# Combine stage of a gated MoE block: first rows loaded in four parts, second rows added by TensorE in PSUM

## The chip, the cores and the metric

The kernel runs on one core of a Trainium2 chip. The metric is the device time of one execution in microseconds; the runs are compared by their median. The engines of a core are named as the profile names them: PE (TensorE's matmuls) and PEld (its weight loads), DVE (VectorE), ACT (ScalarE), POOL (GpSimd) and SP (SyncE, which only issues transfers here). Each has its own queue and takes its instructions in order; they meet through semaphores.

## The reference

8192 tokens of 128 numbers go through a gated cross-attention block and then a gated mixture of experts. Only the end of the second block matters here:

```python
moe = jnp.zeros_like(x)
for e in range(E):                                   # 8 experts, 2 of them per token
    moe = moe + combine[..., e:e + 1] * _expert_ffn(x, w1[e], b1[e], gate[e], w2[e], b2[e])
shared = _expert_ffn(x, sw1, sb1, sgate, sw2, sb2) * jax.nn.sigmoid(shared_weight)
y = moe + shared
mu = jnp.mean(y, axis=-1, keepdims=True)
var = jnp.var(y, axis=-1, keepdims=True)
return (y - mu) * jax.lax.rsqrt(var + LN_EPS) * ln_g + ln_b     # then x + tanh(g_ffn) * this
```

The shared expert has a hidden layer of 256 with a gelu. Every token has two rows of expert results, one for each of its two experts, and a weight for each.

## The kernel before

Three stages follow each other: attention, experts (which leaves the two rows of each token in a DRAM tensor, `results`), and `combine`, which is the stage that the change touches. `combine` starts at 707.7 us of the profiled execution.

`combine` goes through the tokens in 8 groups (`NGR`) of 8 tiles (`GT`) of 128 tokens. A group is two quarters of 4 tiles (`QT`), 512 tokens. The shared expert of the first 4 quarters (`EARLY`), so of groups 0 and 1, was computed in an earlier stage and lies in `xn2T`; that of quarters 4 to 15 is computed here.

- SP loads the two rows of each token of a group into `yin` (L1429), one transfer for the first rows and one for the second, two groups deep. A load waits until the sums of the group two before are complete.
- TensorE computes for each quarter the hidden layer (`hidden`, L1441: two products of 128x128 with 128x512, one for each half of the hidden units) and the output (`shared`, L1450: eight products of 128x128, two adding up for each tile), into one of four PSUM banks. Each float32 product shows in the trace as two matmul records. Its queue is hidden(4), then for each quarter q: hidden(q+1), shared(q).
- ScalarE applies the gelu to the hidden layer (`gelu`, L1577, two instructions per quarter), multiplies second rows by their weight into `second` (`weigh`, L1555, eight per group), scales and shifts the sums by their statistics into `normed` (`scale`, L1563, eight per group), and issues the store of a finished group (`store`, L1569).
- VectorE does for each tile first row x weight + shared expert (`share`, L1472) into `acc`; then once per group adds `second` (`add_second`, L1480); takes the statistics (`stats`, L1485); makes mean and reciprocal deviation of them in 14 small steps (`norm`, L1499 to L1514), which stand between the shares of the next group; and, two groups later, multiplies by `ln_g` and adds the residual (`finish`, L1523 and L1527).

The order on each engine is written out by hand. On ScalarE it is gelu(4), gelu(5), weigh(0), weigh(1), and then for each group g the gelus of quarters 2g+6 and 2g+7, scale(g), store(g-1), weigh(g+2). A gelu waits for its hidden layer and for the shared output that last read its half of `hs`; scale(g) waits for the last step of norm(g); finish(g) waits for scale(g). `acc_step` counts VectorE's shares and adds, `weighed` ScalarE's weighed tiles, `sy_done` TensorE's finished quarters.

Of the kernel before, what the change touches and what calls it, by code (L numbers as in the profile page):

```python
# [26 lines left out]
P = 128  # L27
D = 128
H = 16
# [7 lines left out]
QT = 4  # L37
# [4 lines left out]
EARLY = 4  # L42
# [8 lines left out]
C_ID = 0  # L51
# [1329 lines left out]
def combine(nc, a, NT, results, out, m):  # L1381
# [3 lines left out]
    GT = 2 * QT  # L1385
    GW = GT * D
    H = GT // 2
    NGR = NT // GT
    TOK = NT * P
    SC = FS // P  # L1390
    x_all, xn2T, weight, ln_row = m.x_all, m.xn2T, m.weight, m.ln_row
    sw1, sw2, scols, banks = m.sw1, m.sw2, m.scols, m.banks
    out_rows = out.rearrange("b s d -> (b s) d")
    with ExitStack() as ctx:
        sb, sem = tools(nc, ctx)
        yin = sb("yin", [P, 2, 2, GT, D])
        second = sb("second", [P, 2, GT, D])
# [8 lines left out]
        hs = sb("hs", [P, 2, SC, QW])  # L1406
# [5 lines left out]
            sem("c_" + n) for n in ("weighed", "acc_step", "stat_step", "n_step", "scaled", "res_step"))  # L1412
        stored = [sem(f"stored{i}") for i in range(2)]
        N_STEPS = 14
        A_STEPS = GT + 1

        block = ctx.enter_context(nc.Block())

# [4 lines left out]
        @block.sync  # L1423
        def _(sp):
            def load(g):
                if g >= 2:
                    sp.wait_ge(acc_step, (g - 1) * A_STEPS)
                for k in range(2):
                    sp.dma_start(yin[:, g % 2, k], results[g * GW + k * TOK:g * GW + k * TOK + GW, :]  # L1429
                                 .rearrange("(t p) d -> p t d", p=P)).then_inc(y_in[g % 2], 16)  # L1430

            for g in range(NGR):
                load(g)

        @block.tensor
        def _(pe):
            def hidden(q):
                for c in range(SC):
                    if q >= EARLY + 2:
                        pe.wait_ge(sh_gelued, (q - EARLY - 2) * SC + c + 1)  # L1440
                    pe.matmul(sh_ps[q % 2][c][:, :], sw1[:, c * P:(c + 1) * P], xn2T[:, q * QW:(q + 1) * QW],  # L1441
                              start=True, stop=True).then_inc(sh_done, 1)

            def shared(q):
                pe.wait_ge(sh_gelued, (q - EARLY) * SC + SC)
                if q >= EARLY + 4:
                    pe.wait_ge(acc_step, (q - 4) // 2 * A_STEPS + (q % 2 + 1) * QT)
                for t in range(QT):
                    for c in range(SC):
                        last = pe.matmul(sy_ps[q % 4][:, t * D:(t + 1) * D], hs[:, q % 2, c, t * P:(t + 1) * P],  # L1450
                                         sw2[:, c, :], start=(c == 0), stop=(c == SC - 1))
                last.then_inc(sy_done, 1)

            hidden(EARLY)
            for q in range(EARLY, NGR * 2):
                if q + 1 < NGR * 2:
                    hidden(q + 1)
                shared(q)

        @block.vector  # L1460
        def _(ve):
            def share(g, t):

                if t == 0:
                    ve.wait_ge(y_in[g % 2], (g // 2) * 32 + 32)
                    if g >= 3:
                        ve.wait_ge(scaled, (g - 2) * GT)
                q = g * 2 + t // QT
                kept = xn2T[:, (g * GT + t) * D:(g * GT + t + 1) * D]
                if q >= EARLY and t % QT == 0:  # L1470
                    ve.wait_ge(sy_done, q - EARLY + 1)
                ve.scalar_tensor_tensor(out=acc[:, g % 3, t, :], in0=yin[:, g % 2, 0, t, :],  # L1472
                                        scalar=weight[:, g * GT + t, 0:1],
                                        in1=kept if q < EARLY else sy_ps[q % 4][:, t % QT * D:(t % QT + 1) * D],
                                        op0=ALU.mult, op1=ALU.add).then_inc(acc_step, 1)

            def add_second(g):
                ve.wait_ge(weighed, g * GT + GT)
                ve.wait_ge(acc_step, g * A_STEPS + GT)
                ve.tensor_tensor(acc[:, g % 3], acc[:, g % 3], second[:, g % 2], ALU.add).then_inc(acc_step, 1)  # L1480

            def stats(g, t):
                if t == 0:
                    ve.wait_ge(acc_step, g * A_STEPS + A_STEPS)
                ve.bn_stats(st[:, g % 2, t, :], acc[:, g % 3, t, :]).then_inc(stat_step, 1)  # L1485

            def norm(i, g):

                par = g % 2
                v, aa, bb = tmp[:, 0], tmp[:, 1], tmp[:, 2]  # L1490
                rs, sh = rr[:, par, 0], rr[:, par, 1]
                if g + i > 0:
                    ve.wait_ge(n_step, g * N_STEPS + i)
                if i == 0:
                    if g >= 2:
                        ve.wait_ge(scaled, (g - 1) * GT)
                    ve.wait_ge(stat_step, g * GT + GT)
                    for t in range(GT):
                        ins = ve.bn_aggr(mv[:, t, :], st[:, par, t, :])  # L1499
                elif i == 1:  # L1500
                    ins = ve.tensor_scalar(v, mv[:, :, 1], EPS, None, ALU.add)  # L1501

                elif i == 2:
                    ins = ve.tensor_scalar(tmi[:, :], v.bitcast(I32), 1, None, ALU.logical_shift_right)  # L1504
                elif i == 3:
                    ins = ve.tensor_scalar(rs.bitcast(I32), tmi[:, :], -1.0, RSQRT_MAGIC, ALU.mult, ALU.add)  # L1506
                elif i in (4, 7, 10):
                    ins = ve.tensor_tensor(aa, rs, rs, ALU.mult)  # L1508
                elif i in (5, 8, 11):
                    ins = ve.scalar_tensor_tensor(out=bb, in0=aa, scalar=-0.5, in1=v, op0=ALU.mult, op1=ALU.mult)  # L1510
                elif i in (6, 9, 12):
                    ins = ve.scalar_tensor_tensor(out=rs, in0=bb, scalar=1.5, in1=rs, op0=ALU.add, op1=ALU.mult)  # L1512
                else:
                    ins = ve.scalar_tensor_tensor(out=sh, in0=mv[:, :, 0], scalar=-1.0, in1=rs, op0=ALU.mult,  # L1514
                                                  op1=ALU.mult)
                ins.then_inc(n_step, 1)

            def finish(g):
                for i, (lo, hi) in enumerate(parts(g)):
                    ve.wait_ge(scaled, g * GT + hi)  # L1520
                    if g >= 2 and i == 0:
                        ve.wait_ge(stored[g % 2], (g // 2) * 16)
                    ve.tensor_tensor(res[:, g % 2, lo:hi], normed[:, g % 2, lo:hi],  # L1523
                                     ln_row[:, 0, :].unsqueeze(1).broadcast_to([P, hi - lo, D]),
                                     ALU.mult).then_inc(res_step, 1)
                    ve.wait_ge(res_step, g * 2 + 2 * i + 1)
                    ve.tensor_tensor(res[:, g % 2, lo:hi], res[:, g % 2, lo:hi],  # L1527
                                     x_all[:, (g * GT + lo) * D:(g * GT + hi) * D].rearrange("p (t d) -> p t d", d=D),
                                     ALU.add).then_inc(res_step, 1)

            BEHIND = ((0, 1), (2, 3), (4, 5), (6, 7), (8, 9), (10, 11), (12,), (13,))
            for g in range(NGR):
                for t in range(GT):
                    share(g, t)
                    if g >= 1:
                        for i in BEHIND[t]:
                            norm(i, g - 1)
                add_second(g)
                if g >= 2:
                    finish(g - 2)  # L1540
                for t in range(GT):
                    stats(g, t)
            for i in range(N_STEPS):
                norm(i, NGR - 1)
            finish(NGR - 2)
            finish(NGR - 1)

        @block.scalar
        def _(ac):
            def weigh(g):  # L1550
                ac.wait_ge(y_in[g % 2], (g // 2) * 32 + 32)
                if g >= 2:
                    ac.wait_ge(acc_step, (g - 1) * A_STEPS)
                for t in range(GT):
                    ac.activation(second[:, g % 2, t, :], yin[:, g % 2, 1, t, :], ACT.Copy,  # L1555
                                  scale=weight[:, g * GT + t, 1:2]).then_inc(weighed, 1)

# [24 lines left out]
            weigh(0)  # L1582
            weigh(1)
            for g in range(NGR):
                if g * 2 + EARLY + 2 < NGR * 2:
                    gelu(g * 2 + EARLY + 2)
                    gelu(g * 2 + EARLY + 3)
                scale(g)
                if g >= 1:
                    store(g - 1)  # L1590
                if g + 2 < NGR:
                    weigh(g + 2)
            store(NGR - 1)
            for i in range(2):
                ac.wait_ge(stored[i], 8 * NGR + 16 * i)
# [46 lines left out]
```

## Time and profile before

| | us |
|---|---|
| median of 3 runs | 797.1 |
| lowest, highest | 795.46, 798.14 |
| the profiled execution, its own time | 798.8 |
| its span in the profile | 796.9 |

Over the whole span PE is busy 87% of the time, DVE 78%, ACT 66%, POOL 35%. These are averages over three stages with different limits; the stage in question is the last 89 us, 707.7 to 796.9. The rows shown further down are of that stage. They come from four views: the busy time of each engine in stretches that one chooses (with the granted clock of TensorE, 1.00 for 2.4 GHz and 0.50 for 1.2 GHz), the timeline of one engine (with the idle time before an instruction and what ended it), the chain of waits, and the page. In a timeline, successive rows overlap a little, since an engine starts an instruction before the last one's result is out: what an instruction occupies is the time from its start to the next one's.

### The profile page before, as it was taken

The page shows a single profiled execution, that of the slowest core. Times are in us where ns is not written, and L with a number is a line of the kernel's source. Part 1 is how long each engine was busy: PE and PEld are TensorE (multiplying, and loading weights), DVE is VectorE, ACT ScalarE, POOL GpSimd, SP SyncE. Part 2 cuts the span into 40 slices and gives each one's busy share as a digit, 9 for nine tenths or more (in the row PEclk, how much of TensorE's full clock was granted, in tenths as well). Part 3 has the DMA queues.
Part 4 walks back from the last instruction along what each step waited for, and adds up shares of the span by engine and source line. Part 5 has one row for each costly group of instructions (what it writes and reads, how often), then busy time and mean ns, then how long its engine had stood idle before and what let it go on. Part 6 is the DMA issues. An engine that isn't in the chain of part 4 may idle for free. (4 is left out here: it accounts for less than half of the span.)

```text
span 796.9 us, 25062 instructions
## 1 busy us (share of the span) xinstructions
PE 689.5 (87%) x8074; PEld 540.1 (68%) x8075; DVE 620.2 (78%) x2328; ACT 523.0 (66%) x1117; POOL 277.0 (35%) x293
## 2 busy tenths in 40 slices
PE   1799999999999999999952788999999999967920
PEld 0366666666666666766641588999999999945620
DVE  5488889898998989988783678666666666629998
ACT  1477887888888778887631455666666666628873
POOL 5000022333323223333356335556555565620000
PEclk9999999999999999999975899999999999989975
DMA  4111122333222232311112922222222222244652
GB/s 128 39 42 31 34 67 63 81 86 85 56 61 76 67 102 81 85 38 36 39 49 76 273 57 67 74 76 76 80 76 73 79 76 80 76 124 135 170 145 80
DMA packets 74960, 64.59 MB, mean 81 GB/s; under 512 B 8320, under 2 KB 62848, under 8 KB 74624
## 3 DMA queue, kind: packets, MB, share of 16 engines
q1 hardware_dynamic: 53360, 32.96, 16.4%
q0 software_dynamic: 8448, 17.45, 6.9%
q10 hardware_dynamic: 13072, 13.12, 5.3%
q8 instruction: 49, 0.80, 0.4%
q14 instruction: 31, 0.25, 0.1%
HBM read 36.22 MB, written 23.09 MB: 74 GB/s over the span
## 5 line engine op out<-in xcount | busy, mean ns | idle before, releaser
L179 POOL DMA_INDIRECT expert_lists<-xn,slots x128 | 124.6, 973 | 307.1 <-PE pair L420 210.5
L1251 ACT ACTIVATE hT<-pair,b1g_c,gate_c 128x256 f32<-128x256 f32 x272 | 138.2, 562 | 93.7 <-PE pair L79 93.7
L1376 POOL DMA_INDIRECT expert_results<-y,dest x136 | 141.3, 1039 | 117.2 <-DVE y L1353 96.2
L1190 PE MATMUL pair<-w,hT 128*128 x1088 | 132.6, 275 | 0.0
L1190 PEld LDWEIGHTS pair<-w,hT 128*128 128x128 f32 x1088 | 126.8, 192 | 0.0
L892 ACT ACTIVATE PT<-pair 128x512 f32<-128x512 f32 x128 | 75.5, 591 | 32.8 <-PE pair L433 32.8
L576 DVE TENSOR_REDUCE mx<-pair 128x16 f32<-128x1024 f32 x64 | 77.9, 1217 | 15.4 <-PE pair L403 14.3
L77 PE MATMUL pair<-rT,w_now 128*128 128x256 f32 x276 | 83.6, 303 | 2.9 <-DVE rT L71 2.9
L1324 DVE CAST w_now<-w 128x1024 fp32r x71 | 50.6, 713 | 37.4 <-issue 37.4
L79 PE MATMUL pair<-rT,w_now 128*128 128x256 f32 x276 | 78.1, 283 | 0.0
L78 PE MATMUL pair<-rT,w_now 128*128 128x256 f32 x276 | 78.0, 283 | 0.0
L918 ACT ACTIVATE prob<-pair 128x1024 f32<-128x1024 f32 x64 | 65.7, 1026 | 18.3 <-PE pair L420 17.7
L398 PE MATMUL pair<-kbd,qg 64*64 64x256 f32 x1024 | 71.8, 397 | 0.0
L433 PE MATMUL pair<-cst,prob 128*128 128x128 f32 x512 | 69.9, 279 | 0.0
L592 DVE RECIPROCAL rsum<-pair 128x128 f32<-128x128 f32 x64 | 60.9, 952 | 0.5 <-PE pair L449 0.5
L433 PEld LDWEIGHTS pair<-cst,prob 128*128 128x128 f32 x512 | 54.9, 141 | 5.8
L77 PEld LDWEIGHTS pair<-rT,w_now 128*128 128x128 f32 x276 | 52.7, 191 | 4.4 <-issue 3.8
L69 DVE CAST rT<-pair 128x256 fp32r<-128x256 f32 x70 | 29.6, 423 | 30.2 <-PE pair L1168 30.2
L78 PEld LDWEIGHTS pair<-rT,w_now 128*128 128x128 f32 x276 | 52.9, 192 | 0.0
L79 PEld LDWEIGHTS pair<-rT,w_now 128*128 128x128 f32 x276 | 52.8, 191 | 0.0
L403 PE MATMUL pair<-key_r,mask_hl 128*128 128x512 f32 x128 | 47.8, 455 | 0.0
L603 DVE SCALAR_TENSOR_TENSOR x_all<-pair,gates,x_all 128x128 f32<-128x128 f32 x64 | 22.4, 351 | 31.1 <-PE pair L457 31.1
(182 smaller groups left out, 1418.2 us busy)
## 6 DMA issues: line engine op xcount, KB each, us to landing
rows<-expert_lists SPq DMA_DIRECT2D x70, 130.0 KB, 2.2
yin<-expert_results SPq DMA_DIRECT2D x16, 512.0 KB, 5.5
x_all<-in_x SPq DMA_DIRECT2D x16, 256.0 KB, 4.4
cT<-in_ctx_T SPq DMA_DIRECT2D x16, 256.0 KB, 2.8
pad_k<-in_mask_BxS_ik SPq DMA_DIRECT2D x16, 256.0 KB, 4.3
xn2T<-x2T ACTq DMA_DIRECT2D x16, 256.0 KB, 2.3
w<-in_w ACTq DMA_DIRECT2D x4, 1024.0 KB, 12.2
out<-res ACTq DMA_DIRECT2D x7, 512.0 KB, 4.9
```

Of the source, the lines that this page charges most:

```text
L77: pe.matmul(out, ah, bh, start=True, stop=False)
L78: pe.matmul(out, ah, bl, start=False, stop=False)
L79: return pe.matmul(out, al, bh, start=False, stop=True)
L179: po.indirect_dma_start(lists[:, :], bass.IndirectOffsetOnAxis(ap=m.slots[:, par, t, k:k + 1], axis=0), m.xn2[:, par, t, :], None).then_in ...
L398: pe.matmul(ps[S * b:S * b + S, at:at + 256], qg[rows, par, s, u * P + S * b:u * P + S * b + S], kbd[rows, par, 2 * u + b].rearrange("p j ...
L433: t = pe.transpose(pt_ps[h][:, i * P:(i + 1) * P], prob[:, u % 2, p * P:(p + 1) * P], ident)
L576: ve.tensor_reduce(mx[:, u % 2, :], sc_ps[u % 2][:, :].rearrange("p (h k) -> p h k", k=S), X, ALU.max, negate=True).then_inc(maxed, 1)
L892: ac.activation(PT[:, u % 2, h * 512:(h + 1) * 512], pt_ps[h][:, :], ACT.Copy).then_inc(PT_ready, 1)
L918: ac.activation(prob[:, (u - 1) % 2, :], sc_ps[(u - 1) % 2][:, :], ACT.Exp).then_inc(exped, 1)
L1190: last = pe.matmul(y_ps[par][:, h * D:(h + 1) * D], hT[:, par, c, h * P:(h + 1) * P], w2[:, bass.ds(e, 1), c, :].rearrange("p a d -> p (a ...
L1251: ac.activation(hT[:, par, c, :], h_ps[par][c // 2][:, (c % 2) * SL:(c % 2 + 1) * SL], ACT.Gelu, bias=b1g_c[:, c, bass.ds(e, 1)], scale=ga ...
L1376: po.indirect_dma_start(results[:, :], bass.IndirectOffsetOnAxis(ap=dest[:, par, h, :], axis=0), y[:, par, h, :], None).then_inc(sent[par] ...
```

## The change

The first group's rows are loaded in four parts instead of two transfers: first and second rows of the first four tiles, then of the last four, each with a semaphore of its own (`first_in`). VectorE's shares and ScalarE's `weigh` of group 0 wait for the parts.

From group 2 on (`FROM`), VectorE's `add_second` is gone. TensorE adds the weighed second rows instead: after the eight products of a quarter it waits for the four weighed tiles of that quarter and multiplies them by the identity (`C_ID` in `cst`) onto the same PSUM bank. `start` is now set on the first product of a bank alone, and `sy_done` is counted by the new product. VectorE's shares read the bank as before.

ScalarE's `weigh(g+2)` moves from the end of a round to its start, ahead of the gelus. From group 4 on it waits for `sy_done` (the product that last read its half of `second`), and a load waits for `weighed` beside the shares.

```diff
+        FROM = EARLY // 2
+        first_in = [[sem(f"first_in{i}{k}") for k in range(2)] for i in range(2)]
+        def acc_steps(g):
+            return g * GT + min(g, FROM)
+        def rows_loaded(eng, g, k, t):
+            if g == 0:
+                if t % H == 0:
+                    eng.wait_ge(first_in[t // H][k], 16)
+            elif t == 0:
+                eng.wait_ge(y_in[g % 2], ((g - 2 + g % 2) // 2) * 32 + 32)
...
                 if g >= 2:
-                    sp.wait_ge(acc_step, (g - 1) * A_STEPS)
+                    sp.wait_ge(acc_step, acc_steps(g - 1))
+                    sp.wait_ge(weighed, (g - 1) * GT)
...
+            for i in range(2):
+                for k in range(2):
+                    at = i * H * P + k * TOK
+                    sp.dma_start(yin[:, 0, k, i * H:(i + 1) * H], results[at:at + H * P, :]
+                                 .rearrange("(t p) d -> p t d", p=P)).then_inc(first_in[i][k], 16)
+            for g in range(1, NGR):
                 load(g)
...
                     for c in range(SC):
-                        last = pe.matmul(sy_ps[q % 4][:, t * D:(t + 1) * D], hs[:, q % 2, c, t * P:(t + 1) * P],
-                                         sw2[:, c, :], start=(c == 0), stop=(c == SC - 1))
-                last.then_inc(sy_done, 1)
+                        pe.matmul(sy_ps[q % 4][:, t * D:(t + 1) * D], hs[:, q % 2, c, t * P:(t + 1) * P],
+                                  sw2[:, c, :], start=(t + c == 0), stop=False, skip_group_check=True)
+                pe.wait_ge(weighed, (q + 1) * QT)
+                pe.matmul(sy_ps[q % 4][:, :], m.cst[:, C_ID:C_ID + P],
+                          second[:, q // 2 % 2, q % 2 * QT:(q % 2 + 1) * QT].rearrange("p t d -> p (t d)"),
+                          start=False, stop=True, skip_group_check=True).then_inc(sy_done, 1)
...
-                add_second(g)
+                if g < FROM:
+                    add_second(g)
...
             def weigh(g):
-                ac.wait_ge(y_in[g % 2], (g // 2) * 32 + 32)
-                if g >= 2:
-                    ac.wait_ge(acc_step, (g - 1) * A_STEPS)
+                if 2 <= g < FROM + 2:
+                    ac.wait_ge(acc_step, acc_steps(g - 1))
+                elif g >= 2:
+                    ac.wait_ge(sy_done, (g - 1) * 2 - EARLY)
                 for t in range(GT):
+                    rows_loaded(ac, g, 1, t)
...
             for g in range(NGR):
+                if g + 2 < NGR:
+                    weigh(g + 2)
                 if g * 2 + EARLY + 2 < NGR * 2:
                     gelu(g * 2 + EARLY + 2)
                     gelu(g * 2 + EARLY + 3)
                 scale(g)
                 if g >= 1:
                     store(g - 1)
-                if g + 2 < NGR:
-                    weigh(g + 2)
```

What this does to the queues shows at two places. First TensorE, from the start of the stage (`xn2T,sw` are the hidden layers, two for a quarter, `sw,hs` the shared outputs). Before:

```order
L1441 MATMUL pair<-xn2T,sw 128x512 x4
L1450 MATMUL pair<-sw,hs 128x128 x8
L1441 MATMUL pair<-xn2T,sw 128x512 x2
L1450 MATMUL pair<-sw,hs 128x128 x8
L1441 MATMUL pair<-xn2T,sw 128x512 x2
```

And after, in the same place:

```order
L1460 MATMUL pair<-xn2T,sw 128x512 x4
L1469 MATMUL pair<-sw,hs 128x128 x8
L1472 MATMUL pair<-second,cst 128x512
L1460 MATMUL pair<-xn2T,sw 128x512 x2
L1469 MATMUL pair<-sw,hs 128x128 x8
L1472 MATMUL pair<-second,cst 128x512
L1460 MATMUL pair<-xn2T,sw 128x512 x2
```

A product that reads `second` now stands between the shared output of a quarter and the hidden layer of the quarter two further on.

Second ScalarE, from the start of the stage (`hs` are the gelus, `second` is `weigh`, `normed` is `scale`, the transfer is `store`). Before:

```order
L1577 ACTIVATE hs<-pair,scols 128x512 x4
L1555 ACTIVATE second<-yin,weight 128x128 x16
L1577 ACTIVATE hs<-pair,scols 128x512 x4
L1563 ACTIVATE normed<-acc,rr 128x128 x8
L1555 ACTIVATE second<-yin,weight 128x128 x8
L1577 ACTIVATE hs<-pair,scols 128x512 x4
L1563 ACTIVATE normed<-acc,rr 128x128 x8
L1569 DMA out<-res 128x8x128
```

And after, in the same place:

```order
L1601 ACTIVATE hs<-pair,scols 128x512 x4
L1579 ACTIVATE second<-yin,weight 128x128 x24
L1601 ACTIVATE hs<-pair,scols 128x512 x4
L1587 ACTIVATE normed<-acc,rr 128x128 x8
L1579 ACTIVATE second<-yin,weight 128x128 x8
L1601 ACTIVATE hs<-pair,scols 128x512 x4
L1587 ACTIVATE normed<-acc,rr 128x128 x8
L1593 DMA out<-res 128x8x128
```

The third group's `weigh` has joined the first two (24 instead of 16), and the last of each later round now stands ahead of that round's gelus; from there on each `weigh` is of one group later than at the same place before.

## Rows read from the trace of the kernel before

**Rows 1.** Busy time in stretches of one round: its length, then by engine.

```profile
core 0: us, PE busy (x) PEld busy (x) DVE busy (x) ACT busy (x) POOL busy (x), PEclk, DMA share, GB/s
737.82:747.37 9.55, 9.55 (x59) 7.16 (x58) 9.28 (x41) 8.40 (x22) 0.00 (x0) 1.00 0.59 165
...
766.46:776.01 9.55, 0.00 (x0) 0.00 (x0) 9.28 (x41) 5.63 (x18) 0.00 (x0) 0.71 0.38 108
```

**Rows 2.** Timeline of VectorE, end of one round: start, duration, instruction, idle before.

```profile
751.64 0.16 DVE L1514 SCALAR_TENSOR_TENSOR rr<-mv,rr 128x8 f32<-128x8 f32 x1
751.83 1.23 DVE L1480 TENSOR_TENSOR acc<-acc,second 128x1024 f32<-128x1024 f32 x1
752.97 1.22 DVE L1523 TENSOR_TENSOR res<-normed,ln_row 128x1024 f32<-128x1024 f32 x1
...
755.37 1.63 DVE L1485 BATCH_NORM_STATS2 st<-acc 128x6 f32<-128x128 f32 x8
756.92 0.33 DVE L1472 SCALAR_TENSOR_TENSOR acc<-yin,weight,pair 128x128 f32<-128x128 f32 x1
```

**Rows 3.** Timeline of ScalarE, second and third rounds of the stage.

```profile
729.72 1.26 ACT L1555 ACTIVATE second<-yin,weight 128x128 f32<-128x128 f32 x4
730.88 2.76 ACT L1577 ACTIVATE hs<-pair,scols 128x512 f32<-128x512 f32 x4
733.53 3.19 ACT L1563 ACTIVATE normed<-acc,rr 128x128 f32<-128x128 f32 x8
736.38 0.41 ACTq L1569 DMA_DIRECT2D out<-res  x1
736.90 2.44 ACT L1555 ACTIVATE second<-yin,weight 128x128 f32<-128x128 f32 x8 [0.18 <-issue]
...
742.29 3.19 ACT L1563 ACTIVATE normed<-acc,rr 128x128 f32<-128x128 f32 x8 [0.19 <-DVE rr L1514]
```

**Rows 4.** Timeline of TensorE, from 732 us to its last work.

```profile
732.36 3.31 PE L1450 MATMUL pair<-sw,hs 128*128 128x128 f32 x16 [2.26 <-ACT hs L1577]
735.47 2.31 PE L1441 MATMUL pair<-xn2T,sw 128*128 128x512 f32 x4
...
739.40 1.88 PE L1441 MATMUL pair<-xn2T,sw 128*128 128x512 f32 x4
741.12 1.95 PE L1450 MATMUL pair<-sw,hs 128*128 128x128 f32 x16
742.90 1.88 PE L1441 MATMUL pair<-xn2T,sw 128*128 128x512 f32 x4
...
750.27 2.05 PE L1450 MATMUL pair<-sw,hs 128*128 128x128 f32 x16 [1.98 <-ACT hs L1577]
...
759.79 5.47 PE L1450 MATMUL pair<-sw,hs 128*128 128x128 f32 x32 [2.25 <-ACT hs L1577]
```

**Rows 5.** Busy time and granted clock in stretches behind TensorE's waits.

```profile
733.00:736.00 3.00, 3.00 (x14) 2.80 (x14) 2.97 (x3) 3.00 (x8) 0.00 (x0) 0.50 0.17 51
737.00:740.00 3.00, 3.00 (x20) 2.33 (x19) 2.90 (x22) 3.00 (x10) 0.00 (x0) 1.00 1.14 317
...
760.30:763.60 3.30, 3.30 (x17) 3.30 (x17) 3.24 (x9) 2.99 (x8) 0.00 (x0) 0.50 0.00 0
```

**Rows 6.** Start of the stage: timelines of ScalarE and VectorE, and the page's load row.

```profile
712.91 1.64 ACT L1577 ACTIVATE hs<-pair,scols 128x512 f32<-128x512 f32 x2 [0.61 <-PE pair L1441]
715.66 2.45 ACT L1555 ACTIVATE second<-yin,weight 128x128 f32<-128x128 f32 x8 [1.11 <-DMA yin<-expert_results]
...
718.14 1.23 DVE L1480 TENSOR_TENSOR acc<-acc,second 128x1024 f32<-128x1024 f32 x1 [0.29 <-ACT second L1555]
...
yin<-expert_results SPq DMA_DIRECT2D x16, 512.0 KB, 5.5
```

**Rows 7.** Timeline of VectorE: first share of the last group, VectorE's last instruction.

```profile
776.01 0.33 DVE L1472 SCALAR_TENSOR_TENSOR acc<-yin,weight,pair 128x128 f32<-128x128 f32 x1
...
793.57 0.69 DVE L1527 TENSOR_TENSOR res<-res,x_all 128x512 f32<-128x512 f32 x1
```

More of the change, by code:

```diff
@@ L1414, in combine @@
         N_STEPS = 14
-        A_STEPS = GT + 1
+        FROM = EARLY // 2
[8 more added lines that the diff above has]
+                eng.wait_ge(y_in[g % 2], ((g - 2 + g % 2) // 2) * 32 + 32)
         block = ctx.enter_context(nc.Block())
@@ L1430, in load @@
                                  .rearrange("(t p) d -> p t d", p=P)).then_inc(y_in[g % 2], 16)
-            for g in range(NGR):
+            for i in range(2):
[4 more added lines that the diff above has]
+            for g in range(1, NGR):
                 load(g)
@@ L1446, in shared @@
                 if q >= EARLY + 4:
-                    pe.wait_ge(acc_step, (q - 4) // 2 * A_STEPS + (q % 2 + 1) * QT)
+                    pe.wait_ge(acc_step, acc_steps((q - 4) // 2) + (q % 2 + 1) * QT)
                 for t in range(QT):
                     for c in range(SC):
-                        last = pe.matmul(sy_ps[q % 4][:, t * D:(t + 1) * D], hs[:, q % 2, c, t * P:(t + 1) * P],
-                                         sw2[:, c, :], start=(c == 0), stop=(c == SC - 1))
-                last.then_inc(sy_done, 1)
+                        pe.matmul(sy_ps[q % 4][:, t * D:(t + 1) * D], hs[:, q % 2, c, t * P:(t + 1) * P],
[4 more added lines that the diff above has]
+                          start=False, stop=True, skip_group_check=True).then_inc(sy_done, 1)
             hidden(EARLY)
@@ L1462, in share @@
             def share(g, t):
[L1464 to L1467, printed above, removed]
+                rows_loaded(ve, g, 0, t)
+                if t == 0 and g >= 3:
+                    ve.wait_ge(scaled, (g - 2) * GT)
                 q = g * 2 + t // QT
@@ L1478, in add_second @@
                 ve.wait_ge(weighed, g * GT + GT)
-                ve.wait_ge(acc_step, g * A_STEPS + GT)
+                ve.wait_ge(acc_step, acc_steps(g) + GT)
                 ve.tensor_tensor(acc[:, g % 3], acc[:, g % 3], second[:, g % 2], ALU.add).then_inc(acc_step, 1)
@@ L1483, in stats @@
                 if t == 0:
-                    ve.wait_ge(acc_step, g * A_STEPS + A_STEPS)
+                    ve.wait_ge(acc_step, acc_steps(g + 1))
                 ve.bn_stats(st[:, g % 2, t, :], acc[:, g % 3, t, :]).then_inc(stat_step, 1)
```

## The prediction

> **What bounds the kernel now.** I looked only at the last stage, since the change touches nothing before 707.7 us. Four rounds in its middle, one for each group of 1024 tokens, last 9.55 us each, and VectorE is busy 9.28 us of every one, whether TensorE works 9.55 us in it or not at all [rows 1]. So VectorE sets the pace, ScalarE has about 1.2 us to spare in a round with gelus, and the reader should notice that TensorE's and ScalarE's work is *ahead* of VectorE's: that lead is what the change spends. Inside a round VectorE's order is: eight shares with the norm steps between them, the add of the second rows at L1480, the two passes of `finish`, eight `bn_stats` [rows 2]. The add starts at 751.83 and the next pass at 752.97, so it occupies 1.14 us of a round [rows 2].
>
> **What is removed.** Six of the eight adds go (groups 2 to 7): 6 x 1.14 = 6.8 us off VectorE. Taken alone, and with everything else still in time, a round would be 8.4 us.
>
> **What is added on TensorE.** Twelve products of the identity with 128x512 of `second`, one for each quarter of 512 tokens. The trace has no such product, but it has the same shape in the same type: L1441, whose two matmuls run from 739.40 to the next work at 741.12 [rows 4], so 0.86 us each at the full clock (12 x 0.86 = 10.3 us in all). Adding onto a bank that already holds a sum costs nothing extra in the rows I have: half of L1450's matmuls do so, and 16 records of it take 1.78 us from start to start [rows 4]. The bounds are 0.86 us and, at the lower clock, about twice that; I take 0.86 and count the clock apart.
>
> **What is moved, and the wait that it makes.** This is the term that decides. The new product waits for `weighed`, four tiles of ScalarE's `weigh` of *that* group, and it stands in TensorE's queue ahead of the hidden layer of the next quarter but one. ScalarE's gelu waits for that hidden layer. And ScalarE's own queue now has `weigh(g+2)`, the four gelus of quarters 2g+6 and 2g+7, `scale(g)`, `store(g-1)`, then `weigh(g+3)`. So the next `weigh` can't start until ScalarE has got through its gelus, and the gelus can't start until TensorE has had the previous `weigh`. TensorE can no longer run ahead. (That `weigh` also waits for the product that last read its half of `second` costs nothing: it was done a round before.) Followed from the start of one `weigh` to the start of the next, a round is then a single chain:
>
> - four tiles of `weigh`: 1.26 us [rows 3], with 0.05 for the handing over: 1.31
> - first identity product, 0.86; hidden layer of quarter 2g+6, 1.72; shared output of quarter 2g+5, 1.78; second identity product, 0.86 [rows 4]
> - hidden layer of quarter 2g+7 to its last result, 1.88 [rows 4]
> - handing over and the last gelu, 0.71: four gelus take 2.76 us with the tail of the last (0.1), so 0.66 each [rows 3]
> - `scale(g)`, the issue of the store, and on to the next `weigh`: 733.53 to 736.90, 3.37 [rows 3]
>
> The sum is 12.5 us against VectorE's 8.4 us. VectorE isn't the bound any more: it waits at the first pass of `finish(g)`, which needs `scale(g)`. In the kernel before, that scale was done a whole round early (`scale` starts at 742.29, and the pass that needs it is that of 752.97 [rows 2, 3]), so nothing waited.
>
> **The clock.** In such a round TensorE works 0.86 + 1.72 + 1.78 + 0.86 + 1.72 us of the chain and 1.78 us beside it (the shared output of quarter 2g+6, which needs only the first pair of gelus). That leaves 12.5 - 8.7 = 3.8 us in which it waits. In the trace, waits of 2.25 and 2.26 us are followed by a granted clock of 0.50, that is 1.2 GHz, and one of 1.98 us by work at the full rate [rows 4, 5]. A wait of 3.8 us in every round should bring the lower clock into every round. Its price in the rows: 16 matmuls in 3.31 instead of 1.95 us and the four after them in 2.31 instead of 1.88, together 1.79; or 32 in 5.47 instead of 1.78 + 1.95, which is 1.74 [rows 4]. Bounds per round are therefore 0 and 1.8. I take 1.4, under both rows, because with a longer wait part of the low stretch can pass before TensorE has anything to do. A round is then 13.9 us.
>
> **The first rows in four parts.** ScalarE's first `weigh` waited for the load until 715.66, but its gelus end only at 712.91 + 1.64 = 714.55 [rows 6]. With halves landing earlier it can start there, 1.1 us sooner, and no more than that, however early the first part lands. VectorE's first add, which waited for that `weigh` [rows 6], moves from 718.14 to 717.05 and ends at 718.3. That lets the load of group 2 go; from issue to landing takes 5.5 us in the median [rows 6], and two issues before the second is out about 0.4, so `weigh(2)` starts at 724.2. The load is issued four times instead of twice; SP has nothing else to do there. The later loads wait for the shares alone and for `weighed`, and go out earlier than a 13.9 us round needs them: nothing.
>
> **The sum.** Rounds with gelus are g = 0 to 4, five of them, from `weigh(2)` to `weigh(7)`: 724.2 + 5 x 13.9 = 793.7. At about that moment `scale(4)` has ended and VectorE goes into `finish(4)` and its statistics: 752.97 to 756.92 is 3.95 us [rows 2], so the shares of group 7 start near 797.5 (the first identity product of that group is done about then, and the second before its four shares come up). In the kernel before, from the first share of group 7 to VectorE's end it was 776.01 to 794.26, 18.25 us [rows 7]; without one add 17.1. VectorE ends at 797.5 + 17.1 = 814.6 instead of 794.26: **20.4 us later**. The store behind it doesn't change. The profiled execution took 798.8 us (span 796.9), 1.7 over the median of the runs, 797.1; it would become 819.2, and the median 797.1 + 20.4 = **817.5 us**.
>
> **Rivals.**
> *The clock stays up.* If TensorE's waits do not bring the lower clock, a round is 12.5 us and 5 x 1.4 = 7.0 us go: 810.5. For it: a wait of 1.98 us did no harm [rows 4]. Against it: mine are nearly twice as long.
> *Low clock through more of the round.* The two rows give 1.8 per round: 819.5. If the product were also dearer than L1441, by a third of a microsecond for each of two a round, 3 more: 823.
> *Faster.* VectorE stays the bound. Then the 6.8 us of adds and the 1.1 us at the start come off: 789.2. This happens only where the chain over ScalarE and TensorE closes in less than VectorE's 8.4 us. The point from which it decides: with a round R, VectorE ends at 724.2 + 5R + 3.8 + 17.1, which equals 794.26 at R = 9.8. My chain is 12.5 without any clock loss, so 2.7 us of rows would have to be wrong, or TensorE would have to get at hidden layers past a waiting product. Busy shares speak for it, the order of the queues against it.
> The Trainium skill's page Perfetto Trace Analysis, section Identifying the Most-Contended Engine, says to find the engine with the highest occupancy and to improve that one first. By that rule the change would gain, about 8 us; the trace agrees that VectorE has the highest occupancy in this stage, and what it can't show is a chain that the change itself makes.
> *It doesn't do what it says*, or gain and wait cancel: R near 9.8, 797. Only if `weigh` found its way well ahead of the gelus, which its place in the queue forbids.
>
> **How the numbers follow.** Chances: the forecast with the lower clock 0.70, clock stays up 0.16, more low clock or a dearer product 0.08, faster 0.04, no change 0.02. The range reaches from just under the full-clock case to the dear one: 809 to 823. A difference of 0.3% (2.4 us) is about what a measurement of this kernel can tell from no change. Slower by more than that: 0.94; within: 0.02; faster: 0.04.
>
> **What would show it.** In the profile after: rounds near 14 us from one `weigh` to the next; VectorE idle some 4 to 5 us in each, most of it before L1523's pass and ended by ScalarE's `normed`, a little before the fifth share, ended by TensorE; TensorE idle 3 to 4 us in each before the first identity product, ended by ScalarE's `second`; gelus waiting for L1441 twice a round; granted clock of 0.50 for a part of each round; `weigh(2)` at 724. I am wrong if rounds are near 8.4 us with VectorE busy throughout; and wrong on size if the identity product takes much over 0.86 us at the full clock or if the clock stays at 1.00.

## The result and the profile after

The changed kernel is slower: 820.1 us in the median against 798.4 us of the kernel before in the same comparisons, a ratio of 1.0273 with a 95% interval of 1.0250 to 1.0296. That is 21.7 us. The forecast was 20.4 us and 817.5.

The profiled execution has a span of 821.2 us, and its own time of 823.3 lies above the median. The stage starts at 708.82 in it (the first hidden layer), 1.1 us later than before, for reasons that lie ahead of the stage.

What each engine was busy with, in three rounds from one `weigh` to the next (stretch, its length, then busy time by engine, granted clock):

```profile
core 0: us, PE busy (x) PEld busy (x) DVE busy (x) ACT busy (x) POOL busy (x), PEclk, DMA share, GB/s
740.75:754.75 14.00, 10.69 (x44) 6.52 (x44) 8.24 (x39) 8.51 (x21) 0.00 (x0) 0.88 0.24 63
754.75:768.68 13.93, 10.60 (x44) 6.58 (x44) 8.24 (x39) 8.53 (x22) 0.00 (x0) 0.88 0.38 112
768.68:782.47 13.79, 10.46 (x44) 6.56 (x44) 8.24 (x39) 8.52 (x22) 0.00 (x0) 0.88 0.40 118
```

Beside [rows 1] two things stand out. VectorE's work in a round fell from 9.28 to 8.24 us, which is what the change was to bring, and the round grew from 9.55 to 14 us all the same. And no engine fills it any more: the busiest, TensorE, waits for over 3 us of it. Where every engine waits in every round, the time goes by a chain over several of them. The chain of waits of the kernel after, over one round (start, length, what it was), shows which:

```profile
754.47 0.39 ACT normed L1587
754.85 1.18 ACT second L1579 x4
756.03 0.04 issue
756.07 2.08 PE pair L1472 x2
758.15 2.38 PE pair L1460 x4
760.52 1.78 PE pair L1469 x16
762.31 0.86 PE pair L1472 x2
763.17 0.87 PE pair L1460 x2
...
764.13 0.78 ACT hs L1601
...
765.99 2.78 ACT normed L1587 x7
768.77 0.29 ACT second L1579
```

It starts and ends on ScalarE's `second` (`weigh`) and goes over TensorE's identity product (L1472), hidden layer (L1460), shared output (L1469), second identity product, half a hidden layer, then a gelu (`hs`) and the scale (`normed`). VectorE isn't on it. The same on TensorE's timeline, which answers to [rows 4]:

```profile
756.07 2.08 PE L1472 MATMUL pair<-second,cst 128*128 128x512 f32 x2 [3.32 <-ACT second L1579]
757.94 2.59 PE L1460 MATMUL pair<-xn2T,sw 128*128 128x512 f32 x4
760.36 1.95 PE L1469 MATMUL pair<-sw,hs 128*128 128x128 f32 x16
762.14 1.02 PE L1472 MATMUL pair<-second,cst 128*128 128x512 f32 x2
763.01 1.88 PE L1460 MATMUL pair<-xn2T,sw 128*128 128x512 f32 x4
764.72 1.95 PE L1469 MATMUL pair<-sw,hs 128*128 128x128 f32 x16
```

The first product of a round waits 3.32 us for ScalarE, and then takes 1.87 us to the next work where the second takes 0.87: the first runs at the lower clock. Stretches behind that wait say so, and answer to [rows 5]:

```profile
756.10:759.20 3.10, 3.10 (x4) 1.49 (x5) 3.06 (x13) 1.09 (x4) 0.00 (x0) 0.50 0.67 201
759.50:764.70 5.20, 5.20 (x25) 3.31 (x24) 3.32 (x23) 2.13 (x3) 0.00 (x0) 1.00 0.01 2
```

ScalarE's timeline in the same round, beside [rows 3]:

```profile
754.75 2.44 ACT L1579 ACTIVATE second<-yin,weight 128x128 f32<-128x128 f32 x8
759.76 1.57 ACT L1601 ACTIVATE hs<-pair,scols 128x512 f32<-128x512 f32 x2 [2.58 <-PE pair L1460]
764.13 1.57 ACT L1601 ACTIVATE hs<-pair,scols 128x512 f32<-128x512 f32 x2 [2.79 <-PE pair L1460]
765.22 0.47 ACTq L1593 DMA_DIRECT2D out<-res  x1
765.60 3.17 ACT L1587 ACTIVATE normed<-acc,rr 128x128 f32<-128x128 f32 x8
768.68 0.68 ACT L1579 ACTIVATE second<-yin,weight 128x128 f32<-128x128 f32 x2
```

The gelus, which stood in one block of four [rows 3], now come two by two, and each pair waits 2.6 to 2.8 us for a hidden layer. VectorE's timeline shows where its gain is given back: it waits 1.68 us in the middle of the shares for the second product, and 3.76 us before the pass that needs `normed`.

```profile
763.21 0.35 DVE L1493 SCALAR_TENSOR_TENSOR acc<-yin,weight,pair 128x128 f32<-128x128 f32 x1 [1.68 <-PE pair L1472]
...
768.80 1.23 DVE L1544 TENSOR_TENSOR res<-normed,ln_row 128x1024 f32<-128x1024 f32 x1 [3.76 <-ACT normed L1587]
```

### The profile page after: what moved, and what is told of

The parts are those of the page before. It is cut to its first block and busy times, and to the rows that moved or that the text cites. A ratio compares the mean times of both kernels' runs of the same rounds, so it can differ in the third digit from the quotient of the medians.

```text
span 821.2 us, 25106 instructions
## 1 busy us (share of the span) xinstructions
PE 708.5 (86%) x8098; PEld 548.7 (67%) x8099; DVE 613.8 (75%) x2322; ACT 524.2 (64%) x1117; POOL 277.7 (34%) x293
```

## The experiments

The theory is that of the prediction: a chain that closes over ScalarE *and* TensorE, made by the product's place in TensorE's queue together with the gelus' and the scale's place behind `weigh`, with the lower clock on top. It says more than that the change is slow: each half alone should cost nothing, and opening the chain at either engine should give everything back. The rivals each name one part as the cause. All times below are medians, ratios are to the kernel before on the same chip, with their 95% interval; where a run is set beside the kernel after, it is by the two ratios. In the diffs `...` stands for lines left out.

### One part of the change alone

**parts_only**: the kernel before with the four first loads and their waits, L1429 and the lines that wait for it, and nothing else of the diff.

```diff
...
-            for g in range(NGR):
+            for i in range(2):
+                for k in range(2):
+                    at = i * H * P + k * TOK
+                    sp.dma_start(yin[:, 0, k, i * H:(i + 1) * H], results[at:at + H * P, :]
+                                 .rearrange("(t p) d -> p t d", p=P)).then_inc(first_in[i][k], 16)
+            for g in range(1, NGR):
                 load(g)
...
```

> The kernel before with the first group's rows loaded in four parts, nothing else. If ScalarE's gelus are what the first weigh meets next, VectorE's first add comes about 1 us earlier and the whole is 0.5 to 1.1 us faster than before, near or under what can be measured. If the four parts were the cause of the loss, it would be some 20 us slower.

795.9 us, ratio 0.9974 (0.9960 to 0.9988): 2.1 us faster, more than the 1.1 I had allowed, though the interval reaches from 1.0 to 3.2 us. In the profiled execution the load is issued at 706.62, the gelus are through 6.4 us after it (6.9 in the kernel before [rows 6], where the load is issued at 707.68), and `weigh` starts behind them without a wait:

```profile
710.45 2.55 ACT L1590 ACTIVATE hs<-pair,scols 128x512 f32<-128x512 f32 x3 [0.93 <-PE pair L1455]
712.90 2.43 ACT L1568 ACTIVATE second<-yin,weight 128x128 f32<-128x128 f32 x8
```

So the first reading holds: the load no longer bounds the start, the gelus do. How much that brings depends on how long TensorE's first hidden layers take, and that on its clock (see **The start**, further down).

**weigh_moved**: the kernel before with ScalarE's order of the kernel after.

```diff
             for g in range(NGR):
+                if g + 2 < NGR:
+                    weigh(g + 2)
                 if g * 2 + EARLY + 2 < NGR * 2:
                     gelu(g * 2 + EARLY + 2)
                     gelu(g * 2 + EARLY + 3)
                 scale(g)
                 if g >= 1:
                     store(g - 1)
-                if g + 2 < NGR:
-                    weigh(g + 2)
```

> The kernel before with ScalarE's weigh(g+2) at the start of a round, ahead of the gelus, and nothing else; VectorE still adds the second rows. Theory (a chain that closes over ScalarE AND TensorE): without a product that waits for weigh the chain is open, so within 1 us of before. Rival (ScalarE's new order alone makes the loss, since gelus and scale are held up by a load): 10 us or more slower.

798.1 us, ratio 0.9994 (0.9979 to 1.0009): no change. The order on ScalarE does no harm here, where TensorE doesn't wait for `weigh`.

**zero_product**: the kernel before, and the added product on TensorE, of zeros.

```diff
...
-                last.then_inc(sy_done, 1)
...
+                if q == EARLY:
+                    pe.wait_ge(zeroed, 1)
+                pe.matmul(sy_ps[q % 4][:, :], m.cst[:, C_ID:C_ID + P], zero[:, :],
+                          start=False, stop=True, skip_group_check=True).then_inc(sy_done, 1)
...
+            ve.memset(zero[:, :], 0.0).then_inc(zeroed, 1)
```

> The kernel before plus, in every quarter, the added product of 128x128 with 128x512 in the place where the change has it, but of a tile of zeros that is ready from the start; VectorE still adds the second rows. So it has the work of the product and not its wait. Theory: TensorE has room for 12 x 0.86 = 10.3 us, 0 to 1 us slower than before. Rival (TensorE's added work is the cost, by itself or by the bank it writes): 10 us or more slower.

798.8 us, ratio 1.0005 (0.9989 to 1.0021): no change. TensorE's timeline shows what the product costs at the full clock, 737.17 to 738.04, 0.87 us, just as L1441 [rows 4]; and no wait stands before it.

```profile
735.39 1.95 PE L1452 MATMUL pair<-sw,hs 128*128 128x128 f32 x16
737.17 1.02 PE L1456 MATMUL pair<-zero,cst 128*128 128x512 f32 x2
738.04 1.88 PE L1443 MATMUL pair<-xn2T,sw 128*128 128x512 f32 x4
```

The work of the product is free here, beside VectorE's rounds of 9.55 us. Neither the work nor ScalarE's new order costs anything alone; what is left is the wait for `weigh`, together with that order. The wait in ScalarE's old order can't be run for comparison, as the two queues show: the product of quarter 2g+4 would wait for `weigh(g+2)`, which stood behind the gelu of quarter 2g+6, which needs the hidden layer behind that very product, so neither engine could go on. `weigh` had to move with the product.

### The chain shortened or opened at one engine

**scale_early**: the kernel after, with `scale(g)` ahead of the gelus of its round. TensorE's queue and its wait are as in the kernel after.

```diff
+                scale(g)
                 if g * 2 + EARLY + 2 < NGR * 2:
                     gelu(g * 2 + EARLY + 2)
                     gelu(g * 2 + EARLY + 3)
-                scale(g)
```

> The kernel after with one move on ScalarE: scale(g) ahead of the gelus of its round instead of behind them. TensorE's queue is untouched, the product still waits for weigh ahead of the hidden layers. Theory: scale's 3.1 us then run while TensorE works, so the chain of a round loses them and TensorE's wait (so also the lower clock): rounds of 9.5 to 10 us, within 2 us of before, some 20 us faster than after. Rival (the product's wait on TensorE alone makes the loss): 5 us or less faster than after.

797.9 us, ratio 0.9978 (0.9962 to 0.9995), so level with the kernel before or a little faster, and some 23 us faster than after (1.0273 - 0.9978, of 798 us). On ScalarE's timeline the scale now runs directly behind `weigh`, while TensorE makes the hidden layers; the gelus wait 0.92 us once a round, and a round is 745.98 to 755.22, 9.24 us. The last line is TensorE's, in the same round:

```profile
745.98 2.43 ACT L1579 ACTIVATE second<-yin,weight 128x128 f32<-128x128 f32 x8
748.32 3.17 ACT L1587 ACTIVATE normed<-acc,rr 128x128 f32<-128x128 f32 x8
751.39 1.42 ACT L1601 ACTIVATE hs<-pair,scols 128x512 f32<-128x512 f32 x2
753.74 1.58 ACT L1601 ACTIVATE hs<-pair,scols 128x512 f32<-128x512 f32 x2 [0.92 <-PE pair L1460]
...
747.30 1.12 PE L1472 MATMUL pair<-second,cst 128*128 128x512 f32 x2 [0.25 <-ACT second L1579]
```

Moving eight instructions that cost 3.1 us took 4.7 us off each round. The rest is TensorE's clock: its wait became 0.25 us, and the granted clock of this round is 1.00. The chain isn't open, though. TensorE still waits for `weigh`, ScalarE for a hidden layer and VectorE for a product (0.86 us), each once a round; without the scale the chain closes in 9.24 us, which is less than the 9.55 us of the kernel before. So this run shows that the scale's place in the chain, with the clock that came with it, made the loss; that an open chain gives more is shown by the next one.

**rows_late**: the kernel after, with the product of quarter q behind the shared output of quarter q+1. The gelus, which only need `hs` free, wait for a count of the shared outputs (`sh_out`) instead of `sy_done`. ScalarE's order is as in the kernel after.

```diff
...
+                last.then_inc(sh_out, 1)
+
+            def add_rows(q):
                 pe.wait_ge(weighed, (q + 1) * QT)
                 pe.matmul(sy_ps[q % 4][:, :], m.cst[:, C_ID:C_ID + P],
...
                 shared(q)
+                if q > FROM * 2:
+                    add_rows(q - 1)
+            add_rows(NGR * 2 - 1)
...
-                    ac.wait_ge(sy_done, q - EARLY - 1)
+                    ac.wait_ge(sh_out, q - EARLY - 1)
```

> The kernel after with one move on TensorE: the identity product of quarter q stands behind the shared output of quarter q+1 instead of right behind its own, and the gelus wait for the shared output alone. ScalarE's queue is untouched. Theory: the hidden layers that the gelus need are then no longer behind the product that waits for weigh, the chain opens, rounds near 9 us: 1 to 5 us faster than before, 22 us or more faster than after. Rival (ScalarE's order closes the chain by itself): within 5 us of after.

795.8 us, ratio 0.9963 (0.9948 to 0.9977): 3 us faster than before, and 3.1% or 25 us faster than after. One place later in one queue, with a count of its own for the gelus, was enough. The chain of waits in the middle of the stage now lies on TensorE alone, without a gap:

```profile
740.10 1.72 PE pair L1461 x4
741.82 1.78 PE pair L1470 x16
743.60 0.86 PE pair L1477 x2
744.46 1.72 PE pair L1461 x4
```

Two quarters of 1.72 + 1.78 + 0.86 make a round of 8.72 us, and that is the bound of these rounds now, not VectorE's 8.4: with the wait gone, TensorE's added work, free in zero_product, is next in line.

**rows_late4**: the same with `FROM = 4`, so that VectorE adds the second rows of groups 2 and 3, and TensorE those of groups 4 to 7 alone. Beside rows_late this is the only change:

```diff
-        FROM = EARLY // 2
+        FROM = 4
```

> As the run before it, and the second rows of groups 2 and 3 are added by VectorE as in the kernel before; TensorE adds those of groups 4 to 7 alone, in whose time it has less else to do. Theory: four of VectorE's adds go (4 x 1.14 us) without a round that TensorE or ScalarE bounds, plus what the four parts bring: 4 to 7 us faster than before.

792.1 us, ratio 0.9916 (0.9895 to 0.9938): 6.7 us faster than before and the best of all versions here. VectorE's timeline shows rounds of 8.3 us, near the 8.4 that the prediction gave VectorE alone, with no wait in them:

```profile
749.84 1.22 DVE L1555 TENSOR_TENSOR res<-normed,ln_row 128x1024 f32<-128x1024 f32 x1
...
758.14 1.22 DVE L1555 TENSOR_TENSOR res<-normed,ln_row 128x1024 f32<-128x1024 f32 x1
```

TensorE still takes 8.7 us for two quarters with products, but it comes to them with the lead of two groups without any, and its last work in the stage starts at 766.88, while VectorE goes on to the end. (Rows_late and rows_late4 hold the four parts as well, worth about 2 us of it by parts_only.)

### The clock's share, and the parts undone

**busy_wait**: the kernel after, with more work on TensorE.

```diff
-                for t in range(QT):
-                    for c in range(SC):
-                        pe.matmul(sy_ps[q % 4][:, t * D:(t + 1) * D], hs[:, q % 2, c, t * P:(t + 1) * P],
-                                  sw2[:, c, :], start=(t + c == 0), stop=False, skip_group_check=True)
+                for _ in range((5 if q == EARLY else 2) if q % 2 == 0 else 1):
+                    for t in range(QT):
+                        for c in range(SC):
+                            pe.matmul(sy_ps[q % 4][:, t * D:(t + 1) * D], hs[:, q % 2, c, t * P:(t + 1) * P],
+                                      sw2[:, c, :], start=(t + c == 0), stop=False, skip_group_check=True)
```

> The kernel after, but TensorE does the shared output of even quarters twice (of quarter 4 five times), the repeat overwriting the first with the same values, just ahead of the wait for weigh. It adds 9 times 1.8 us of work and removes nothing; each repeat lies in a wait of about 3.3 us. Theory (the lower clock is worth about 1.4 us of each round): granted clock near 1.00 through the stage, rounds of 12.5 instead of 14.0 us, 5 to 8 us faster than after. Rival (the clock costs nothing here): same as after. Rival (TensorE's work is the bound): up to 9 us slower than after.

812.1 us, ratio 1.0175 (1.0152 to 1.0197), against the change's own 1.0273: 16 us of added matmuls made the changed kernel about 8 us faster. Rounds behind the first are 12.3 us and the granted clock in them 1.00:

```profile
737.02:749.33 12.31, 10.78 (x60) 7.71 (x60) 8.23 (x39) 8.52 (x21) 0.00 (x0) 1.00 0.26 72
749.33:761.65 12.32, 10.78 (x60) 7.72 (x60) 8.22 (x39) 8.53 (x22) 0.00 (x0) 1.00 0.42 125
```

TensorE's wait before the product is 1.54 us instead of 3.32, and the product takes 0.96 us to the next work, near the 0.86 of the full clock, instead of 1.87:

```profile
745.38 3.73 PE L1470 MATMUL pair<-sw,hs 128*128 128x128 f32 x32
750.65 1.12 PE L1473 MATMUL pair<-second,cst 128*128 128x512 f32 x2 [1.54 <-ACT second L1580]
751.61 1.88 PE L1460 MATMUL pair<-xn2T,sw 128*128 128x512 f32 x4
```

So the loss of 21.7 us splits into about 8 us of clock and 14 us of chain. The clock's share is rather more than less: the first round of busy_wait (723.01 to 737.02, 14.0 us) still has a mean granted clock of 0.88.

**no_parts**: the kernel after with the first rows loaded in two transfers, as before.

```diff
...
-            for i in range(2):
-                for k in range(2):
-                    at = i * H * P + k * TOK
-                    sp.dma_start(yin[:, 0, k, i * H:(i + 1) * H], results[at:at + H * P, :]
-                                 .rearrange("(t p) d -> p t d", p=P)).then_inc(first_in[i][k], 16)
-            for g in range(1, NGR):
+            for g in range(NGR):
                 load(g)
...
```

> The kernel after with the first group's rows loaded as before, in two transfers. Theory: the parts bring the start of the chain forward by 1 to 2 us, of which the round that follows may give some back: 0 to 2 us slower than after. Rival (the parts are part of the loss): faster than after.

823.6 us, ratio 1.0313 (1.0284 to 1.0342), against 1.0273 (1.0250 to 1.0296) with the parts: slower by 0.4%, some 3 us, with intervals that overlap. The direction agrees with parts_only; the size isn't settled by these runs beyond 0 to some 6 us. The traces show little of it at the start: `weigh(2)` begins 17.50 us into the stage without the parts (723.33 - 705.83) and 17.38 with them. What stands out in the profiled execution without them is one round of 15.35 us (778.58 to 793.93), in which the first hidden layer takes 3.62 us.

## Why the prediction was right, point by point

**The chain.** The closed loop over `weigh`, product, hidden layer, gelu and scale is what the chain of waits shows, in that order. Rounds from the first `weigh` in question to the last, 726.20 to 796.19, five of them, are 14.0 us in the mean against 13.9 forecast (14.55, 14.00, 13.93, 13.79, 13.72). Shown from both sides: neither half alone costs anything (weigh_moved, zero_product), and one move on either engine gives the loss back (scale_early, which takes the scale out of the chain; rows_late, which opens it).

**Its terms.** In the round from 754.75: `weigh` to the product 1.32 (forecast 1.31); product and hidden layer 1.87 + 2.42 (0.86 + 1.72 and 1.4 for the clock); shared output 1.78 (1.78); second product 0.87 (0.86); hidden layer and gelu to the scale 763.01 to 765.60, 2.59 (1.88 + 0.71 = 2.59); scale to the next `weigh` 765.60 to 768.68, 3.08 (3.37). Two terms were off and balanced each other, which is luck. The clock cost 1.71 us in this round, where I took 1.4. From round to round the first product and the hidden layer behind it take 4.91, 4.38, 4.29, 4.15 and 4.09 us against 2.58 at the full clock, so the clock cost 2.33, 1.80, 1.71, 1.57 and 1.51 us, in the mean 1.8: what the two rows said, and beyond them in the first round, which follows a wait of 10.19 us. My reason for going under the rows, that with a longer wait part of the low stretch would pass unused, isn't borne out: the product behind the wait takes 1.69 to 1.87 us in every round of this execution, so the lower clock was on it nearly from its start, and of the five rounds the one behind the longest wait was the dearest. Why the cost falls from round to round isn't shown. And the scale was 0.3 us shorter in every round, since the issue of the store no longer stands between it and the next `weigh` (last section). At the full clock the round was forecast at 12.5 and busy_wait shows 12.3. VectorE's idle time in this round, 3.76 + 1.68 = 5.4 us, is a little over the 4 to 5 of the signs.

**The product's price.** 0.86 to 0.87 us at the full clock, as its nearest row said, where TensorE comes to it without a wait (zero_product, rows_late); 0.96 behind a wait (busy_wait, scale_early).

**The start.** From the first issue of a load to VectorE's first add it was 718.14 - 707.68 = 10.46 us; I forecast 1.1 less. The profiled execution after shows 718.73 - 708.78 = 9.95, parts_only 715.37 - 706.62 = 8.75. The step that failed in size is that the gelus end at 714.55: they hang on four hidden layers whose length goes with the clock. Their eight matmuls took 6.73 us in the execution after, at a mean granted clock of 0.53; 6.00 before, at 0.60; and 5.53 in parts_only, at 0.65. So `weigh(2)` started 17.4 us into the stage instead of 16.5: 0.6 of that by the gelus, and 0.3 because the load of group 2 took longer than I gave it.

**The end.** I wrote that the second product of the last group is done before VectorE's four shares come up. It isn't: TensorE waits 3.32 us for the last `weigh`, falls to the lower clock once more (0.50 granted, 797.50 to 802.90), and VectorE waits 1.36 us in the middle of the last group.

```profile
797.50 2.08 PE L1472 MATMUL pair<-second,cst 128*128 128x512 f32 x2 [3.32 <-ACT second L1579]
799.37 3.62 PE L1469 MATMUL pair<-sw,hs 128*128 128x128 f32 x16
802.79 1.49 PE L1472 MATMUL pair<-second,cst 128*128 128x512 f32 x2
```

```profile
804.32 0.35 DVE L1493 SCALAR_TENSOR_TENSOR acc<-yin,weight,pair 128x128 f32<-128x128 f32 x1 [1.36 <-PE pair L1472]
...
817.85 0.69 DVE L1548 TENSOR_TENSOR res<-res,x_all 128x512 f32<-128x512 f32 x1
```

VectorE ends 109.7 us after the stage's first hidden layer (818.54 - 708.82) instead of 86.5 (794.26 - 707.73), so this execution lost 23.2 us in the stage; the 2.8 us over my 20.4 are 0.9 at the start, 0.5 in the rounds and 1.4 at the end. With the 1.1 us ahead of the stage and what lies outside the spans its own time is 24.5 us over the one before; the medians lie 21.7 apart, since the profiled execution after is 3.2 us above its median and the one before 0.4 us above that of its runs. What makes up those 3.2 us isn't shown, since only this execution was traced; that the medians came within 1.3 us of the forecast, while this execution missed it by 2.8 in the stage alone, is in part luck.

**The rivals.** "The clock stays up" was wrong and well priced: it gave 810.5, and busy_wait, which makes it nearly come true, took 812.1. What spoke for it, a wait of 1.98 us that did no harm, isn't told apart by its length: in weigh_moved a wait of 1.95 us is followed by a granted clock of 0.50 (763.90 to 767.10).

```profile
763.31 5.47 PE L1450 MATMUL pair<-sw,hs 128*128 128x128 f32 x32 [1.95 <-ACT hs L1577]
```

"Low clock through more of the round" had the clock's term right, 1.8, and its 819.5 lies nearer to what was measured (797.1 + 21.7 = 818.8) than my 817.5; its dearer product wasn't there. "Faster" was wrong, and its deciding point, a round of 9.8 us, agrees with scale_early: at 9.24 us a round it comes out level with the kernel before or just ahead. The rule that the prediction takes from the Trainium skill (Perfetto Trace Analysis, Identifying the Most-Contended Engine), to improve the engine with the highest occupancy first, would have chosen this change: VectorE's busy time did fall by 1.04 us a round, and the time went up.

## What to carry to other kernels

Before work is moved from a full engine to one with room, write down what the moved instruction waits for and what stands behind it in its new queue; if that includes something which the producer of the awaited value itself needs, the engines take turns, and the sum of their turns replaces the longest of their busy times. An accumulation that waits can stand a step later in the queue than the work that it adds to, behind whatever others need sooner, with a count of its own for those who only need the buffers, as in rows_late. And an engine's spare time is a matter of stretches: the same product was free beside VectorE's rounds of 9.55 us, was the bound at 8.72, and was free again at 8.3 where two groups without it had given TensorE a lead.

## What the runs showed of the hardware that was not expected

More work on TensorE made the stage faster: repeats of 1.8 us in waits of 3.3 us kept the granted clock at 1.00 in four of five rounds (busy_wait), where without them it was 0.50 for some 3 us of every round.

A transfer's issue on ScalarE's queue can start ahead of arithmetic that stands before it in the program, so the order of the starts isn't the order of the queue. In the kernel after, `store` stands behind the eight `normed` of its round, and is issued at 765.22, before the first of them starts at 765.60; all that it waits for is long there. In the kernel before, the first issue came 0.3 us before the end of the scale [rows 3], and in the next four rounds it had to wait for VectorE's pass, and `weigh` behind it waited too:

```profile
745.93 0.40 ACTq L1569 DMA_DIRECT2D out<-res  x1
746.44 2.45 ACT L1555 ACTIVATE second<-yin,weight 128x128 f32<-128x128 f32 x8 [0.96 <-DVE res L1527]
```
